# All four stages as one program per engine, with the first routing tiles inside attention's last step and the first expert's weights beside the shared expert

**Profiler page.** The page is one execution under the profiler, slowest core; times in us unless marked ns, Lnnn a source line. Parts: engine busy times, 40 slices in busy tenths (PEclk is TensorE's granted clock), DMA queues, the critical chain, the costliest instruction groups (busy, mean ns, idle before and its releaser), DMA issues. The chain is left out here.

```text
span 1911.2 us, 35105 instructions
## 1 busy us (share of the span) xinstructions
PE 1791.3 (94%) x10509; PEld 1556.8 (81%) x10509; DVE 1306.1 (68%) x2679; ACT 1028.1 (54%) x2238; POOL 567.7 (30%) x910
## 2 busy tenths in 40 slices
PE   5999599999999999999999975999949999999997
PEld 3788488888888888888888865898849999999996
DVE  3999567777777777776777754545347777777774
ACT  3444365565565556556556543332136666666663
POOL 2555411111111111111111113211724445444543
PEclk9999899999999999999999986999979999999999
DMA  4345422122122122222222108662768888888884
GB/s 124 117 146 168 137 93 86 58 89 93 52 87 93 59 80 93 63 76 93 71 68 92 61 9 213 199 201 71 144 215 228 236 238 236 234 237 236 234 238 76
DMA packets 206702, 255.23 MB, mean 134 GB/s; under 512 B 44865, under 2 KB 162817, under 8 KB 206657
## 3 DMA queue, kind: packets, MB, share of 16 engines
q1 hardware_dynamic: 187024, 209.93, 36.5%
q0 software_dynamic: 19632, 44.75, 10.6%
HBM read 189.49 MB, written 53.06 MB: 127 GB/s over the span
## 5 line engine op out<-in xcount | busy, mean ns | idle before, releaser
L640 POOL TENSOR_TENSOR rs<-var,aminus_half 128x4 f32<-128x4 f32 (+2 forms) x128 | 137.7, 1076 | 755.1 <-DVE var L972 755.1
L810 PE MATMUL proj_ps<-aw,hn 128*128 (+3 forms) x1146 | 298.2, 400 | 6.2 <-DVE aw L1098 3.5
L810 PE MATMUL proj_ps<-aw,o_t 128*128 (+3 forms) x1152 | 289.3, 400 | 0.0
L810 PEld LDWEIGHTS proj_ps<-aw,o_t 128*128 128x128 f32 (+1 forms) x1152 | 208.3, 185 | 47.1
L1949 PE MATMUL egu_ps<-ext_hi,ew_hi 128*128 128x256 f32 x840 | 238.1, 284 | 6.0 <-DVE ext_lo L2014 5.0
L810 PEld LDWEIGHTS proj_ps<-aw,hn 128*128 128x128 f32 (+1 forms) x1146 | 202.8, 185 | 48.4 <-issue 4.5
L1949 PE MATMUL egu_ps<-ext_hi,ew_lo 128*128 128x256 f32 x840 | 235.0, 280 | 0.0
L1949 PE MATMUL egu_ps<-ext_lo,ew_hi 128*128 128x256 f32 x840 | 234.9, 280 | 0.0
L1999 DVE TENSOR_TENSOR ew_lo<-eraw,ew_hi 128x896 fp32r<-128x896 f32 x120 | 131.3, 1094 | 74.4 <-ACT ew_hi L1892 74.1
L1949 PEld LDWEIGHTS egu_ps<-ext_hi,ew_hi 128*128 128x128 f32 x840 | 159.6, 190 | 18.2 <-issue 12.0
L1949 PEld LDWEIGHTS egu_ps<-ext_lo,ew_hi 128*128 128x128 f32 x840 | 159.3, 190 | 0.0
(11 more groups left out here) (228 smaller groups left out, 4183.9 us busy)
## 6 DMA issues: line engine op xcount, KB each, us to landing
hn<-normed_t SPq DMA_DIRECT2D x32, 1472.0 KB, 7.2
eraw<-in_L_ffn_w SPq DMA_DIRECT2D x120, 224.0 KB, 3.7
eraw<-in_L_ffn_w SPq DMA_DIRECT2D x120, 192.0 KB, 4.0
eraw<-in_L_ffn_w SPq DMA_DIRECT2D x90, 256.0 KB
sxt<-normed_t SPq DMA_DIRECT2D x8, 1472.0 KB, 7.8
normed_t<-ht POOLq DMA_DIRECT2D x16, 512.0 KB, 4.4
normed_t<-fht SPq DMA_DIRECT2D x16, 512.0 KB, 4.6
xin<-in_x SPq DMA_DIRECT2D x16, 460.0 KB
```

Of the source, the lines that this page charges most:

```text
L640: pool.tensor_tensor(rs[0:R, s, 0:n], var[0:R, s, 0:n], minus_half[0:R, 0:n], ALU.pow)\
L810: mm = pe.matmul(out, lhs, rhs, start=start and n == 0, stop=stop and n == len(pairs) - 1)
```

**Starting point.**

| | before |
|---|---|
| median of 3 runs | 1915.35 us (1913.5 to 1916.46) |
| the profiled execution | 1913.05 us, span 1911.2 us |
| PE busy | 1791.3 us (94%), x10509 |
| PEld busy | 1556.8 us (81%) |
| DVE busy | 1306.1 us (68%) |
| ACT busy | 1028.1 us (54%) |
| POOL busy | 567.7 us (30%) |
| mean granted TensorE clock | 0.97 |

**Computes.**

```python
x = layer_norm(x.reshape(128, 23, 1024), g1, b1, 1e-6)      # 2944 tokens
h = layer_norm(x @ W + b, g2, b2, 1e-6)                     # 512 wide
q, k, v = project(_layernorm(h), Wq, Wk, Wv)                # 16 heads, 4 kv heads, 128 wide, q and k normed
h = h + softmax(q @ k.T / sqrt(128)) @ v @ Wo               # within each sequence of 23 tokens
xf = _layernorm(h)
scores = softmax(xf @ gate_w)                               # 8 experts
sel = top_k(scores + expert_bias, 2)
out = silu(xf @ sw1) * (xf @ sw3) @ sw2                     # shared expert, 448 wide
out[token] += silu(xs @ w1[e]) * (xs @ w3[e]) @ w2[e]       # xs = xf[token] * score, for both experts e of sel
h = h + out
```

**Patch.** The two later stages lose their own blocks: every engine runs its part of all four stages one after the other, and waits for what it needs of the stage ahead by that stage's semaphores (`attention[...]`, `sharing[...]`) instead of for the end of all engines. Steps 0 to 5 of the third stage, which handle its first tiles, are called as `ahead(engine, n)` from attention's last step, on ScalarE, TensorE and VectorE. The shared expert's weights are loaded once attention's last raw products are done, and GpSimd writes most constants of routing after the first six steps. The queue of loads asks for the first routed expert's weights ahead of the last window's stores, and the first quarter of them is split beside the last window. The buffers of both stages are laid out anew so that what is written early overlaps nothing still in use; each of the expert's weight buffers becomes a tile of its own. In the first stage the three broadcast vectors are loaded after the first tile and the weights, the split and the bias product are divided around the first tile, and tile 0 is projected before the bias product is finished (the bias is only wanted when its result is copied).

```diff
@@ -48,9 +48,9 @@
     return ROWS[i % TPW]
-def run_steps(eng, turns, per, lag, step, peeled=1, between=None):
-    for n in range(peeled * per):
+def run_steps(eng, turns, per, lag, step, peeled=1, between=None, done=0):
...
@@ -159,10 +160,12 @@
         XHAT, PROJ, LN2, LN3, HT = 1, 3, 4, 5, 6
         def on_sync(sp):
             with nc.allow_non_contiguous_dma("columns of two short vectors"):
-                sp.dma_start(g1_col[:], g1.rearrange("(c p) -> p c", p=P)).then_inc(consts_in, 16)
-                sp.dma_start(b1_col[:], b1.rearrange("(c p) -> p c", p=P)).then_inc(consts_in, 16)
-            for row, vector in ((g2_row, g2), (b2_row, b2), (bias_row, b)):
-                sp.dma_start(row[:], vector.partition_broadcast(P)).then_inc(consts_in, 16)
+                sp.dma_start(g1_col[:], g1.rearrange("(c p) -> p c", p=P)).then_inc(cols_in, 16)
+                sp.dma_start(b1_col[:], b1.rearrange("(c p) -> p c", p=P)).then_inc(cols_in, 16)
+            def load_rows():
+                for row, vector in ((bias_row, b), (g2_row, g2), (b2_row, b2)):
+                    sp.dma_start(row[:], vector.partition_broadcast(P)).then_inc(rows_in, 16)
...
@@ -184,6 +187,8 @@
                     load(at)
                     if first(at, 1):
                         load_weights()
+                    elif first(at, 2):
+                        load_rows()
             tile_steps(sp, 0, step)
...
+                pool.wait_ge(cols_in, 16 * 2)
+                for c in range(XC):
+                    pool.tensor_scalar(b1_wide[:, c, :], zeros[:], b1_col[:, c:c + 1], None, ALU.add)\
+                        .then_inc(b1_spread, 1)
             def power(n, at):
...
@@ -229,15 +235,17 @@
                 for n, lag in enumerate((0, PROJ, LN2)):
                     if at := back(u, i, lag):
                         power(n, at)
+                        if n == 0 and first(at, 1):
+                            spread_b1()
                 if at := back(u, i, HT):
                     store(at)
...
-                        weights_high()
+                        weights_high(range(0, 2))
                 if at := back(u, i, LN3):
                     R = rows_of(at[1])
...
+                    if first(at, 1):
+                        weights_high(range(2, XC))
                 if at := back(u, i, LN3):
                     h_high(at)
             tile_steps(act, LN3, step, between)
         def on_tensor(pe, between):
...
-                mm = pe.matmul(acc[:, 0, :], b1_wide[:, c, :], w_raw[:, c, :], start=c == 0, stop=c == XC - 1)
-            mm.then_inc(bias_mm, 1)
+            def bias_product(chunks):
+                for c in chunks:
+                    pe.wait_ge(b1_spread, c + 1)
+                    pe.wait_ge(w_in[c], 16)
+                    mm = pe.matmul(acc[:, 1, :], b1_wide[:, c, :], w_raw[:, c, :], start=c == 0, stop=c == XC - 1)
+                if XC - 1 in chunks:
+                    mm.then_inc(bias_mm, 1)
...
@@ -335,22 +347,39 @@
             def step(u, i):
                 if at := back(u, i, XHAT):
                     patches_t(at)
+                    if first(at, 1):
+                        bias_product(range(0, XC // 2))
+                        project(at)
+                    elif first(at, 2):
+                        bias_product(range(XC // 2, XC))
                 if at := back(u, i, LN3):
                     h_t(at)
-                if at := back(u, i, XHAT + 1):
+                if (at := back(u, i, XHAT + 1)) and not first(at, 1):
                     project(at)
             tile_steps(pe, LN3, step, between)
         def on_vector(dve, between):
-            def weights_low():
...
@@ -369,19 +398,17 @@
             def step(u, i):
                 new, to_h = back(u, i, 0), back(u, i, LN2)
                 if (at := back(u, i, XHAT)) and first(at, 1):
-                    dve.wait_ge(consts_in, 16 * 5)
-                    weights_low()
-                if at := back(u, i, XHAT + 1):
-                    k, R = at[1] % 2, rows_of(at[1])
-                    for half in range(2):
-                        dve.wait_ge(xt_hi_done, 2 * number(at) + half + 1)
-                        chunks = slice(half * KC, half * KC + KC)
-                        dve.tensor_tensor(xt_lo[:, k, chunks, 0:R], xt_ps[:, 2 * k + half, :, 0:R],
-                                          xt_hi[:, k, chunks, 0:R].bitcast(F32), ALU.subtract)\
-                            .then_inc(xt_lo_done, 1)
+                    dve.wait_ge(cols_in, 16 * 2)
+                    weights_low(range(0, 2))
+                    patches_low(at)
+                    weights_low(range(2, XC))
+                if (at := back(u, i, XHAT + 1)) and not first(at, 1):
+                    patches_low(at)
                 projected = back(u, i, PROJ)
                 if at := projected:
                     k, R = at[1] % 2, rows_of(at[1])
+                    if first(at, 1):
...
+STEPS = 2 * TURNS
...
@@ -925,6 +965,8 @@
                 if front:
                     keys_values(1)
                     query(1, range(2, KC))
+                else:
+                    ahead(pe, 2)
                 if rear:
                     denominators(2)
                     attended(1)
...
@@ -1036,6 +1084,8 @@
                     probs_low(1)
                 if front:
                     sums(0)
+                else:
+                    ahead(dve, 0)
                 if rear:
                     residual(0)
                     reciprocals(0)
...
@@ -1158,57 +1247,59 @@
         mv = sb("fmv", [P, 3, 2])
         ve = sb("fve", [P, 3])
...
@@ -1272,7 +1363,8 @@
         ranks_ps = gate_ps[:, 0:TILES * EXPERTS].rearrange("p (t e) -> p t e", e=EXPERTS)
         counts_ps = ht_ps[:, 0, 0:EXPERTS]
-        def on_sync(sp):
+        def on_sync(sp, first_expert):
+            sp.wait_ge(*attention["raw_done"])
             sp.dma_start(gate[:], gate_w.rearrange("(c p) e -> p c e", p=P)).then_inc(consts_in, 16)
             sp.dma_start(bias_row[:], bias.partition_broadcast(P)).then_inc(consts_in, 16)
...
@@ -1309,12 +1401,15 @@
                     if i == TPU - 1:
                         for stored in ht_stored:
                             sp.wait_ge(stored, 16)
+                        sp.wait_ge(*attention["w_lo_done"])
                         load(0)
                 elif not (known(u) and u == SHARED) and i == MC:
                     sp.wait_ge(gu_done, MC * u)
                     load(u)
+            for i in range(TPU):
+                step(0, i, None)
             shared_steps(sp, step)
             for k in range(3):
                 sp.wait_ge(rows_stored[k], 16 * TILES // 3)
@@ -1327,47 +1422,21 @@
             for n in range(TILES):
                 w, j = divmod(n, TPW)
+                if n == (WIN - 1) * TPW:
+                    sp.wait_ge(slots_ready, 3)
+                    sp.wait_ge(w_lo_done, KC + MC)
+                    first_expert(sp)
                 sp.wait_ge(h_added, n + 1)
                 sp.dma_start(out[w * WT + P * j:w * WT + P * j + ROWS[j], :], h_sb[0:ROWS[j], n, :])\
                     .then_inc(h_stored, 16)
...
                     pool.wait_ge(shift_steps, 2 * N + 2)
                     pool.tensor_tensor(shift[0:R, col], shift[0:R, col], rstd[0:R, col], ALU.mult)\
                         .then_inc(rstd_ready, 1)
-            shared_steps(pool, step)
+            for i in range(TPU):
+                step(0, i, None)
+            def constants_of_routing():
...
+                for k in range(2):
+                    for j in range(TPW):
+                        pool.iota(payload[:].rearrange("p (w j) k n -> p j k n w", j=TPW)[:, j, k, 0, :],
+                                  pattern=[[WT, WIN]], base=P * j, channel_multiplier=1).then_inc(consts, 1)
+            def with_constants(u, i, v):
+                if known(u) and u == 1 and i == 1:
+                    constants_of_routing()
+                step(u, i, v)
+            shared_steps(pool, with_constants)
...
+        def ahead_scalar(act, n):
+            step, _, _ = scalar_steps(act)
+            if n == 1:
+                act.wait_ge(*attention["raw_done"])
+                act.wait_ge(*attention["v_moved"])
+                act.wait_ge(*attention["turned"])
+            if n == 2:
+                act.wait_ge(consts_in, 32)
+                act.copy(gate_parts[:, :, 0, :], gate[:]).then_inc(gate_hi_done, 1)
+            if n == 4:
+                act.wait_ge(*attention["w_lo_done"])
+            step(0, n, None)
...
+        def ahead_tensor(pe, n):
+            step, _, _ = tensor_steps(pe)
+            if n == 2:
+                pe.wait_ge(*attention["normalised"])
+                pe.wait_ge(*attention["v_lo_done"])
+            if n == 3:
+                pe.wait_ge(gate_ready, 1)
+            step(0, n, None)
+        def on_tensor(pe):
+            step, gate_and_up, down = tensor_steps(pe)
```

(120 more changed lines are left out.)

301 lines of the change are left out of this document (169 added, 132 removed).

**After the run.** The edit saved 1.7% of the run time.

The changed kernel takes 1881.07 us (median of four runs, 1878.44 to 1884.18) against 1914.42 us for the kernel before (four runs, 1913.2 to 1916.46): 33.4 us less, a ratio of 0.9825 with a 95% interval of 0.9807 to 0.9843. The forecast was 1872 us with a range of 1860 to 1890 us, so the time lies inside it, with 33 us won where 43 were expected: 1.7% where 2.2% was forecast.

The account below looks back on a forecast made before the run. The prediction took TensorE as full inside the stages and idle only where they meet. Savings of 7 + 24 + 12 = 43 us at three places gave 1872 us, with a range of 1860 to 1890 us.

Parts of the forecast that it names:

- The start: Kernel start to first projection: TensorE's 16.8 us wait loses about 4 us, the gap before the projection another 3; 7 us.
- The handover to the shared expert: Attention to shared expert: 36 us of barrier, weight loads and six first tiles, about 12 us taken back; 24 us won.
- The handover to the routed experts: Shared to routed experts: without barrier, weights already there, the gather starts some 6 us earlier and lands sooner; 12 us.
- The routed stage: Rest of the routed stage, after its handover: should keep its pace, with no gain counted.
- The rival of the forecast: Routed blocks: buffer places or later second weight load slow 30 blocks by over 1.5 us each, about 1920 us; slower: 0.02.

**Why the prediction was right about the direction and promised 10 us too much.**

**The main cause of the gain.** TensorE lost less time where attention hands over to the shared expert: the stretch from attention's last weight split to the first shared product fell from 62.43 to 42.36 us, 20.1 of the 31.5 us between the two profiles. The four profiles with the overlap agree on it, with 41.53 to 42.36 us. The runs take it apart, by undoing one thing after another in this order. With the six first tiles put back behind attention's last step it was 51.29 us, so the overlap is 8.9 us; with the stage's weight loads held back as well 54.34 us, so loading early is 3.05 us; with a barrier besides 54.87 us, so the barrier is 0.5 us. The last 7.6 us, up to the 62.43 us before, are left for the order of work inside the stage: the gate's split and GpSimd's constants no longer stand ahead of the first tile, which is turned 4.75 us after attention's last add instead of 10.91 us. That last share is a difference of two profiles with this reading of their rows, and not a run of its own. In whole times the kernel with overlap, early loads and barrier all undone won 24.3 us over the kernel before and the changed kernel 33.4 us, 9.1 us apart; the stretch says 12.5 us, of which 2.8 us came back at the next handover (13.98 us where the changed kernel took 16.82) and 2.7 us in attention, whose clock rose sooner.

**Step by step.**

- *The start was to win 7 us.* The first projection came 9.4 us earlier (32.72 to 23.32 us), but the second tile's only 5.3 us earlier (39.92 to 34.66 us), because the second half of the bias product still stands ahead of it, 3.60 us long. The last tile of the stage kept 5.4 us. The stated way was wrong in one half: the 16.8 us wait was to lose 4 us and lost nothing, as TensorE's first instruction starts at 16.99 us where it was 16.82 us. What changed is what it does first. The first tile's statistics began 3.5 us sooner (16.32 to 12.84 us), so it is turned first, and only half of the bias product stands ahead of its projection. As a sum the term was 1.6 us too large.
- *A loss that the forecast did not have.* Between there and attention's last step 2.9 us were given back. Its first products ran longer at the lower of the granted clock's two levels, 1.2 GHz: twelve key and value products took 2.93 us where they took 1.66 us before. In the profile of another kernel with the same code up to there they took 1.72 us. Of the six profiles with the new start, four had the long stretch ahead of attention's first turn (15.1 to 15.3 us) and two the short one (11.7 and 12.2 us); both with the old start had the short one (12.1 and 12.8 us). So the loss comes and goes with the same code; whether the new start makes it likelier stays open. The Trainium skill says in "TensorE: Matmul & The Clock Gate", Part 1, that the same kernel shows different numbers of slow matmuls from run to run; these traces agree, with 2.93 and 1.72 us.
- *The handover to the shared expert was to win 24 us, 36 less 12.* The form was right: attention's last step, from its last weight split to its last add, grew by 13.2 us (26.29 to 39.46 us), and the wait behind it shrank by 33.2 us (36.14 to 2.90 us). Both parts were judged 1 to 3 us too well, as 12 us given back and 36 won. The forecast saw the six first tiles, the weight loads and the barrier in these 36 us. They are worth 8.9, 3.05 and 0.5 us; the order of each engine's first work in the stage, 7.6 us, it did not name.
- *The handover to the routed experts was to win 12 us*, six from a gather that starts earlier and the rest from one that lands sooner. It won 9.9 us (26.72 to 16.82 us). The gather was issued 2.7 us sooner after the shared expert's last add (9.40 to 6.69 us), not 6, since GpSimd still waited 5.42 us for its own last scatter to land. In the five other profiles without a barrier there that scatter let it go sooner, after 2.1 to 2.7 us, and the gather came 3.8 to 4.0 us after the add, 5.4 to 5.6 us sooner than before. The difference goes with the weight loads: from 6 to 4 us ahead of the add they still ran at 260 GB/s in the changed kernel's profile, and the DMA engines moved 6 to 21 GB/s in the others that load early.

  What kept GpSimd in the kernel before was the barrier: its last instruction ahead of it, a drain, began once the scatter had landed, 1.1 us after the add's start, and took 4.23 us.

  The landing was the larger half: 9.97 us from issue to the scaling of the rows became 4.80 us. With the expert's weights loaded late the same gather took 10.69 us and the stretch 21.31 us, so the loads beside it are the cause. The Trainium skill, "DMA: Bandwidth & Descriptors", section "Issuing engines are not separate DMA queues", says that transfers of all issuing engines run on the same 16 DMA engines and interleave; the trace agrees, with 10.69 us beside the loads and 4.80 us without them.

  In four profiles with early weights and no barrier the whole stretch took 13.9 to 14.1 us, 12.7 us less than before. Against these, late weights cost about 7.3 us, and a barrier put back, with a quarter of the weights split only behind it, about 4.8 us. So the forecast's two halves of 6 us were near the truth, and the changed kernel's own profile fell 2.8 us short of them.
- *The routed stage was to keep its pace.* It lost 2.0 us of 483. TensorE's waits in that stage, changed kernel first and then the kernel before (total us, times, longest):

```profile
PE egu_ps L2155 <- DVE ext_lo L2222: 5.5, 14, 2.8
```

```profile
PE egu_ps L1949 <- DVE ext_lo L2014: 5.0, 2, 4.8
```

Without the longest, which is the handover, that is 2.7 us in 13 block starts against 0.2 us in one. VectorE finishes the low part of the turned rows just as TensorE needs it, about 0.2 us late in half of the blocks. The six other runs with this stage took 483.4 to 486.1 us for the stretch, so the pace is kept to about 0.1 us a block; why the phase differs was not tried.

**The rival of the forecast,** buffer places or a second weight load that slow the routed blocks by over 1.5 us each, to 1920 us, did not come: 2.0 us over 30 blocks is 0.07 us each.

Taken together: 7 became 5.4 less 2.9, 24 became 20.1, 12 became 9.9, the shared stage between them was 1.6 us shorter, which the forecast had not counted, and the routed stage and the tail took 2.5 us back. The 1.6 us are not shown to come from the change: the same stage took 212.5 to 214.3 us in the three other kernels with the overlap, more than the 210.3 us before. Each of the three terms had the right sign and was taken 1.6 to 4 us too large, since parts of the idle time were not given up: the second tile's bias product, the longer tail, and in this execution the scatter's landing.

**What to carry to other kernels.**

When two stages meet, read what each engine does first in the later stage, in order, before blaming the barrier: here constants and a small weight split ahead of the first tile go with 7.6 us and the barrier at that place with 0.5 us, and both were moved in a kernel that keeps this barrier. Then read which engine ends the earlier stage last: a barrier right behind GpSimd's indirect stores cost about 4.8 us, since GpSimd's drain of 4.40 us began when the last of them had landed, and a barrier that came 31 us after its drain cost 0.5 us. Work pulled into the tail of the stage ahead makes that tail longer; with the six first tiles wholly behind attention, 24.97 us lay between attention's last add and the first shared product, and the overlap took 22.1 us of that away but made the tail 13.1 us longer, so 8.9 us were won. Load what a later stage needs not only early but at a time when no gather is under way whose rows the next products wait for: the gather took 4.80 us without the loads and 10.69 us beside them. The same goes for the scatter ahead of it, which kept GpSimd for 5.42 us with the loads still running and for 2.1 to 2.7 us without.

**What the runs showed of the hardware.**

- A barrier has no fixed price. Between attention and routing the engines began 0.3 us after the last add's end (1144.22 to 1144.51 us before), and adding it cost 0.5 us. Ahead of the routed experts GpSimd began 4.26 us after the last add's end with the barrier (1371.29 to 1375.55 us). GpSimd's own DRAIN fills nearly all of that, from 1370.9 us on for 4.40 us; in the kernel before it took 4.23 us there, and 1.98 us at the end of attention, 31 us ahead of the last add. Why it is longer behind indirect stores is open.
- The last indirect store of a row of them let GpSimd go after 2.1 to 2.7 us in five profiles, where the DMA engines had moved 5 to 21 GB/s from 6 to 4 us ahead of the last add, and after 5.42 us in the changed kernel's, where it was 260 GB/s.
- The same shared stage, from its first product to its last add, took 208.8 to 214.3 us in eight profiles. So a whole time alone does not tell a part of 3 us from nothing; the stretch around the part has to be read too, in more than one profile.
